# Batch 0 of a fused attention and expert layer enters through a reordered load, projection and store chain

### Which function is being tuned?

```python
def layer(x, w_attn, w_proj, w_router, gate, up, down):    # x: 8 x 512 x 256, f32
    n = layernorm(x)
    q, k, v = split(n @ w_attn)                  # 16 heads of 16 columns
    att = softmax(where(causal, q @ k.T * 0.25, -inf))
    x = x + (att @ v) @ w_proj
    n = layernorm(x).reshape(4096, 256)
    top_w, top_i = top_k(softmax(n @ w_router), 8)          # 64 experts
    top_w = top_w / top_w.sum(-1)
    # each expert takes at most its first 128 tokens, in order
    y = down[e](silu(gate[e](n)) * up[e](n)) for each chosen e
    return x + sum(top_w * y)
```

### What does the change do?

Only the entry of batch 0 is changed. The load of x goes ahead of the weights in one queue, instead of beside them on another. ACT runs a one-column activation at the start. The Q and K jobs 2 and 3 and both V jobs of batch 0 write into four PSUM banks that the scores use later, instead of taking turns in two. SP stores each part as soon as that part is ready, instead of all three of a job when the last is. The first half's Q stack is loaded by ACT's queue, its K stack by SP's. The fill of the stack's rows of ones is written as 32-bit words instead of 16-bit ones. PE waits on the V jobs and on the last remainder of batch 0 where the borrowed banks are next written.

```diff
+        FIRST_BANK = {("qk", 2): 2, ("qk", 3): 3, ("v", 0): 4, ("v", 1): 5}
+        def bank_of(name, k, b):
+            n = BANK.get((name, k), 0)
+            return FIRST_BANK.get((name, k), n) if isinstance(b, int) and b == 0 else n
+        banks = ps_jobs + ps_max[0:2] + ps_exp
...
+        def load_rows(eng, b, par, half, run, side):
+            row, q_slot, k_slot, blocks = run
+            m, st, slot = (1, Ks, k_slot) if side == "K" else (0, Qs, q_slot)
+            h0 = half * H // 2
+            src = parts_d[b, m, half, slot:slot + blocks, :, :, :]
+            eng.dma_start(st[par][row:row + 2 * D * blocks - 1:2, h0:h0 + H // 2, :],
+                          src.rearrange("n d h t -> (n d) h t")).then_inc(s_stk[half], 16)
...
         def _(sp):
+            sp.dma_start(xa[:, :, :], x_v[0]).then_inc(s_xa, 16)
+            sp.dma_start(wqkv[:, :, :], w_attn.rearrange("(a p) n -> p a n", p=P)).then_inc(s_w, 16)
+            sp.dma_start(wp[:, :, :], w_proj.rearrange("(a p) n -> p a n", p=P)).then_inc(s_w, 16)
+            sp.dma_start(wr[:, :, :], w_router.rearrange("(a p) n -> p a n", p=P)).then_inc(s_w, 16)
...
-                def store_parts(b, k):
-                    due(sp, s_p3, 4, b, k + 1)
+                def store_parts(b, k, each=False):
+                    if not each:
+                        due(sp, s_p3, 4, b, k + 1)
                     for n in range(3):
+                        if each:
+                            sp.wait_ge((s_p1, s_p2, s_p3)[n], k + 1)
...
                         if first_batch:
-                            load_stacks(i + 1, (rep + 1) % 2, half, PST // 2 * (half + 1))
+                            load_stacks(0, 0, half, PST // 2 * (half + 1), "K" if half == 0 else "KQ")
...
-                    pool.memset(Ks[1][KROWS:P, :, :], 1.0).then_inc(s_ones[1], 1)
+                    pool.memset(Ks[1][KROWS:P, :, :].bitcast(F32), TWO_ONES).then_inc(s_ones[1], 1)
...
-            act.dma_start(wqkv[:, :, :], w_attn.rearrange("(a p) n -> p a n", p=P)).then_inc(s_w, 16)
-            act.dma_start(wp[:, :, :], w_proj.rearrange("(a p) n -> p a n", p=P)).then_inc(s_w, 16)
-            act.dma_start(wr[:, :, :], w_router.rearrange("(a p) n -> p a n", p=P)).then_inc(s_w, 16)
+            act.wait_ge(s_zero, 1)
+            act.activation(junk[:, 0:1], zeros[:, 0:1], ACT.Identity).then_inc(s_table, 1)
             act.wait_ge(s_vones, 2)
...
+                        if isinstance(i, int) and i == -1 and (p, f) == (6, 0):
+                            act.wait_ge(s_pst, PST // 2)
+                            for run in RUNS:
+                                load_rows(act, 0, 0, 0, run, "Q")
...
+                if isinstance(i, int) and i == 0:
+                    pe.wait_ge(s_rest, 4)
...
                 if isinstance(b, int) and b == 0 and n == 0:
+                    pe.wait_ge(s_v, 2)
                     pe.wait_ge(s_ones[0], 1)
...
-                    dve.memset(Ks[0][KROWS:P, :, :], 1.0).then_inc(s_ones[0], 1)
+                    dve.memset(Ks[0][KROWS:P, :, :].bitcast(F32), TWO_ONES).then_inc(s_ones[0], 1)
```

More of the change, by code:

```diff
@@ L14 @@
+import struct
 from contextlib import ExitStack
@@ L71 @@
 KB_OF_PART = ((0, 3), (1, 2))
+TWO_ONES = struct.unpack("<f", struct.pack("<I", 0x3F803F80))[0]
 WRING = 24
@@ L176, in attention @@
         s_passed = sem("passed")
+        s_table = sem("activation_table_in")
         s_zero = sem("zeros_ready")
@@ L331, in store_parts, with load_stacks @@
                                      part[n][:, k, :]).then_inc(s_pst, 16)
-                def load_stacks(b, par, half, stored):
+                def load_stacks(b, par, half, stored, sides="KQ"):
                     due(sp, s_pst, PST, b, stored, apart=s_passed)
[L335 to L342, removed]
+                    for run in RUNS:
+                        for side in sides:
+                            load_rows(sp, b, par, half, run, side)
+                if on(1) and not (isinstance(i, int) and i <= 0):
                     due(sp, s_xn, TT, i, TT)
@@ L363, in body @@
                     if on(1):
-                        store_parts(i + 1, 2 * half)
-                        store_parts(i + 1, 2 * half + 1)
+                        store_parts(i + 1, 2 * half, first_batch)
+                        store_parts(i + 1, 2 * half + 1, first_batch)
                         if first_batch:
-                            load_stacks(i + 1, (rep + 1) % 2, half, PST // 2 * (half + 1))
+                            load_stacks(0, 0, half, PST // 2 * (half + 1), "K" if half == 0 else "KQ")
                 if on(0):
@@ L488, in take @@
             def take(name, k, b, par):
-                ps_job = ps_jobs[BANK.get(("qk" if name == "part1" else name, k), 0)]
+                ps_job = banks[bank_of("qk" if name == "part1" else name, k, b)]
                 job_a = ps_job[:, :].rearrange("p (a t) -> p a t", a=CC)
@@ L588, in job @@
             def job(name, k, b):
-                ps_job = ps_jobs[BANK[name, k]]
+                ps_job = banks[bank_of(name, k, b)]
                 job_b = ps_job[:, :].bitcast(BF16)
@@ L645, in body @@
             def body(i, rep):
-                last = {BANK[j[2], j[3]]: (j, i - 1) for j in JOBS if there(rep - 1, j[4])}
+                last = {bank_of(j[2], j[3], i - 1 + j[4]): (j, i - 1) for j in JOBS if there(rep - 1, j[4])}
+                if isinstance(i, int) and i == 0:
+                    pe.wait_ge(s_rest, 4)
                 for p in range(PAIRS):
@@ L659, in body @@
                                 continue
-                            bank = BANK[name, k]
+                            bank = bank_of(name, k, i + off)
                             if bank in last:
@@ L765, in take @@
             def take(name, k, b):
-                ps_job = ps_jobs[BANK.get((name, k), 0)]
+                ps_job = banks[bank_of(name, k, b)]
                 if name == "qk":
```

### Where does the old version spend its time?

One profiled execution on the slowest core, in us unless ns is written; L12 is line 12 of the kernel. 1 busy time (PEld: TensorE's weight loads), 2 busy tenths in 40 slices (PEclk: granted clock), 3 DMA queues, 4 the chain that ended last, 5 costly groups with the idle time before them and its releaser, 6 DMA issues. The chain is left out here.

```text
span 775.8 us, 15353 instructions
## 1 busy us (share of the span) xinstructions
PE 611.3 (79%) x4062; PEld 367.3 (47%) x4062; DVE 534.1 (69%) x2184; ACT 385.6 (50%) x816; POOL 350.0 (45%) x538
## 2 busy tenths in 40 slices
PE   2588899899999997999999994852588777777840
PEld 1233444446545544545546452431477655666630
DVE  1477667678889987889989992477277565655530
ACT  2225675576775684676685773521133333333310
POOL 3504343252352351352352431200587888888870
PEclk9967999899999999899999997875599999999985
DMA  3445517228228138128136117530289888855547
GB/s 112 117 129 155 139 47 199 57 89 211 92 84 219 64 108 198 64 84 218 65 114 162 63 37 210 173 126 34 83 201 212 184 186 186 187 93 92 97 66 226
DMA packets 74813, 100.52 MB, mean 130 GB/s; under 512 B 8800, under 2 KB 69216, under 8 KB 71520
## 3 DMA queue, kind: packets, MB, share of 16 engines
q1 hardware_dynamic: 61488, 77.36, 35.1%
q0 software_dynamic: 12288, 18.88, 14.1%
q10 hardware_dynamic: 944, 3.21, 1.3%
HBM read 68.22 MB, written 35.00 MB: 133 GB/s over the span
## 5 line engine op out<-in xcount | busy, mean ns | idle before, releaser
L855 DVE CUSTOM_DVE_ANT_0 junk<-ps_max,causal 128x512 bf16<-128x512 f32 (+3 forms) x512 | 225.8, 484 | 42.6 <-PE ps_max L680 41.3
L449 POOL TENSOR_SCALAR_AFFINE_SELECT pT<-pT 128x256 f32<-128x256 f32 (+1 forms) x320 | 116.4, 372 | 236.2 <-ACT pT L567 233.7
L567 ACT ACTIVATE pT<-ps_exp 128x512 f32<-128x512 f32 x320 | 179.8, 593 | 81.7 <-PE ps_exp L696 80.8
L680 PE MATMUL ps_max<-Ks,Qs 96*128 96x512 bf16 (+3 forms) x512 | 128.5, 316 | 16.6 <-DMA Qs<-parts_d 8.2
L696 PE MATMUL ps_exp<-Qs,Ks 99*128 99x512 bf16 (+3 forms) x512 | 125.3, 308 | 8.3 <-DMA Qs<-npT 7.1
L989 POOL DMA_INDIRECT acc_d<-ys,dst_idx x64 | 101.5, 1586 | 26.3 <-issue 18.4
L711 PE MATMUL ps_pv<-pT,Va 128*32 128x512 f32 (+3 forms) x1024 | 98.4, 456 | 2.6 <-ACT oT L501 2.6
L680 PEld LDWEIGHTS ps_max<-Ks,Qs 96*128 96x128 bf16 x512 | 44.0, 100 | 117.1 <-DVE rowmax L855 50.3
L979 POOL DMA_INDIRECT xe<-table_d,src_idx x64 | 63.3, 989 | 21.0 <-issue 15.2
L1150 PE MATMUL ps_h<-xeT,expert_weights 128*96 128x128 f32 x512 | 71.1, 284 | 0.0
L1033 DVE SCALAR_TENSOR_TENSOR gated<-th,ps_h 96x128 f32<-96x128 f32 x64 | 18.1, 283 | 72.5 <-ACT th L1081 72.5
(11 more groups left out here) (114 smaller groups left out, 976.0 us busy)
## 6 DMA issues: line engine op xcount, KB each, us to landing
parts_d<-part SPq DMA_DIRECT2D x96, 128.0 KB
Ks<-parts_d SPq DMA_DIRECT2D x16, 384.0 KB, 4.3
Qs<-parts_d SPq DMA_DIRECT2D x16, 384.0 KB, 5.3
expert_weights<-in_L_ffn_gate_proj_dram SPq DMA_DIRECT2D x64, 96.0 KB, 2.7
expert_weights<-in_L_ffn_up_proj_dram SPq DMA_DIRECT2D x64, 96.0 KB, 2.8
expert_weights<-in_L_ffn_down_proj_dram SPq DMA_DIRECT2D x64, 96.0 KB, 3.2
table_d<-row SPq DMA_DIRECT2D x8, 640.0 KB, 3.1
xa<-in_L_attn_x_dram SPq DMA_DIRECT2D x8, 512.0 KB, 6.7
```

Of the source, the lines that this page charges most:

```text
L449: pool.affine_select(out=diag, in_=diag, compare_op=ALU.is_ge, fill=0.0, base=0, pattern=[[0, blocks], [1, P]], channel_multiplier=-1)\
L567: act.activation(dst, src, ACT.Exp, scale=SCALE).then_inc(s_exp, 1)
L680: mm = pe.matmul(ps_max[n % MBANKS][:, at:at + w], Qs[par][0:KROWS, h, P * qb:P * qb + P], Ks[par][0:KROWS, h, 0:w], start=True, stop=True)
L855: dve.tensor_tensor_reduce(junk[:, o:o + w], ps_max[n % MBANKS][:, at:at + w], causal[:, T - w:T], 1.0, 0.0, ALU.add, ALU.max, rowmax[:, q ...
```

### What were the times without the change?

| what | value |
|---|---|
| median of 3 runs | 772.94 us (772.51 to 775.43) |
| profiled execution | 777.54 us, span 775.8 us |
| PE busy | 611.3 us, 79% of the span |
| DVE busy | 534.1 us, 69% |
| ACT busy | 385.6 us, 50% |
| POOL busy | 350.0 us, 45% |
| mean granted TensorE clock | 0.916 |
| first score matmul of batch 0 (from the span's start) | 40.60 us |

### What was expected?

One chain for batch 0 bounds the kernel until the first score matmul, PE afterwards; savings of 1.3 + 1.5 + 0.5 + 1.7 + 1.0 = 6.0 us take 772.9 to 767.0 us, between 763.5 and 770.8 us.

### Did it help?

The kernel now needs 0.63% less time.

The changed kernel took 770.06 us (767.36 to 774.31, 12 runs) where the kernel before, run beside it, took 773.2 us (768.8 to 777.57, 12 runs). The ratio is 0.9937, 95% interval 0.9911 to 0.9962, that is 4.9 us faster (2.9 to 6.9 us). The forecast was 767.0 us, or 5.9 us faster.

A forecast was written before the change was run, and what follows sets the result against it.

The forecast's parts named there:

- one chain until the first scores: Entry of batch 0: one chain bounds the kernel until the first score matmul at 40.60 us; PE sets the pace afterwards.
- what this chain saves passes to the end nearly whole: After the entry: its saving shifts everything behind it and the end by nearly the same amount, with no later absorbing wait.
- x landing sooner because it no longer shares with the weights: Head of the entry: x, landing at 7.41 us beside the weights, lands an estimated 1.5 us sooner when loaded alone.
- The table load taken out of the chain: Between shift and norm: the table load of 1.28 us leaves the chain when moved to the start, counted as 1.3 us.
- Four further PSUM banks: Q and K jobs 2 and 3: separate banks end their waiting, bringing ACT's and POOL's parts perhaps 0.5 us forward.
- Parts stored one by one: Stores after job 1: the last goes out by about 27.3 us instead of 28.98, or 1.7 us sooner.
- Stack loads issued from two queues: First half's six stack loads: three per queue save about 1.9 us of issue, of which 1.0 us is counted.
- The reason given in the forecast for halving this term: Stack loads: 1.0 of 1.9 us counted, since transfers are busy and the second half's stores come sooner beside them.
- The forecast's way to a slower time: Granted clock after the entry: two further dips of some 4.3 us give about 775.6 us; chance of slower 0.05.

### Why the prediction came out close, and where its terms were off

The cause of the outcome is the head of the entry, that is, x loaded ahead of the weights and the activation table loaded at the start. With this head and nothing else changed, the kernel took 0.9944 of the time before (0.992 to 0.9968), 4.3 us less; with everything but that head it took 0.9992 (0.9975 to 1.0009), 0.6 us less. The whole change measured 0.9937 (0.9911 to 0.9962), 4.9 us less.

The forecast said that the kernel waits on one chain until the first scores, and that what this chain saves passes to the end nearly whole. The chain was right. That a shift passes on was borne out where the shift was large: with the load of x held back so that the first scores came 9.98 us later, the kernel took 9.4 us more (6.0 to 12.8 us), and with the head alone the first scores came 4.50 us sooner and the time fell by 4.3 us. For smaller ones it was not confirmed: with everything but the head the first scores came 3.10 us sooner in the trace and the time fell by 0.6 us (at most 1.9 us), and with x first but the table load left in the chain they came 2.84 us sooner and the time fell by 0.8 us (from 3.3 us faster to 1.8 us slower). Each of these starts is from one execution, in which the link through the Q and K matmuls alone varies by 1.5 us.

For the whole change, the first scores started 5.11 us sooner, and the time fell by 4.9 us. The forecast of 767.0 us, 5.9 us off the time before, erred by 1.0 us in the change (its terms add up to 6.0 us, which gives 766.9 us), and the forecast of the first scores, 34.6 us, by 0.9 us. Single terms erred by up to 1.6 us, some up and some down, so that the sum came out nearer than its parts: that was luck.

- **x landing sooner because it no longer shares with the weights, estimated at 1.5 us.** Mis-sized: the statistics, the first work on x, started at 4.47 us instead of 7.41 us, 2.94 us sooner. Beside the weights VectorE idled 6.36 us for x, ahead of them 3.42 us, and 3.26 us where this order was the only change. The split of the head into x and table rests on the traces; with x first and the table load left in place the time was 0.999 (0.9957 to 1.0023), which decides nothing by itself.
- **The table load taken out of the chain, 1.3 us.** Right: from the start of the shift, the last step of the statistics, to the start of the norm it took 1.54 us before and 0.26 us after, 1.28 us less. The Trainium skill, on the page "ScalarE: Activation LUTs", section "What ACT_TABLE_LOAD costs", gives 1,283 ns for the load and about 1,380 ns of drain besides for a switch of tables. The trace agrees with the first figure, and the drain shows in no term of this chain.
- **Four further PSUM banks, so that Q and K jobs 2 and 3 (counted from 0) don't wait, 0.5 us.** Wrong: nothing, because there was no such wait. The first half of the stacks needs only jobs 0 and 1, which kept their two banks, and in the kernel before PE ran all sixteen Q and K matmuls from 16.35 us on in one piece. ACT's first part of job 2 followed that of job 1 by 1.71 us in both kernels, and from ACT's first part of job 1 to the start of POOL's part of job 1 it took 2.91 us with two banks and 2.90 us with six. What came sooner was the V jobs, which ACT had taken by 29.45 us, long before the first scores at 35.49 us.
- **Parts stored one by one, each when it is ready, 1.7 us.** Right in mechanism and near in size: from POOL's part of job 1 to the first stack load it took 4.43 us instead of 6.34 us, 1.9 us less. With the stores put together again and all else kept it was 6.42 us.
- **Stack loads issued from two queues, 1.0 us.** Wrong in sign or nothing. From the first load to the first scores the four kernels built on the old entry, with one queue, took 8.76 to 9.19 us, the changed kernel with its second queue taken away 9.02 us, and the three kernels with two queues 8.86 to 9.80 us. The issue was shorter, the transfers were not: in the trace 192 packets of 8 KB ran from 33.27 to 39.74 us before, 6.47 us, and from 27.58 to 34.42 us after, 6.84 us. The last load, a Q run, now landed 7.7 us after its issue instead of 5.5 us, so the time saved in issuing was spent waiting for the transfer.

The landing times, by issue, in the kernel before (size, then us to landing):

```profile
Qs<-parts_d SPq DMA_DIRECT2D x1, 384.0 KB, 4.8
...
Qs<-parts_d SPq DMA_DIRECT2D x1, 128.0 KB, 5.5
```

and in the kernel after:

```profile
Qs<-parts_d ACTq DMA_DIRECT2D x1, 384.0 KB, 6.0
...
Qs<-parts_d ACTq DMA_DIRECT2D x1, 128.0 KB, 7.7
```

The Trainium skill, on the page "DMA: Bandwidth & Descriptors", section "Issuing engines are not separate DMA queues", says that transfers issued by different engines run on the same 16 transfer engines, and that issuing from several saves only the time of issuing. The trace agrees, with 6.84 us for the same 1.57 MB. The reason given in the forecast for halving this term, that the second half's stores would come in beside the loads, was wrong too: their 1 KB packets started at about 33.9 us, when the loads were all but through.

A term was missing: the pace of the first Q and K matmuls, which took 0.41 us off the gain of the first scores in the traced pair. It varies between executions of the same code (see the last section), so it is taken as scatter and not as an effect of the change.

The forecast's way to a slower time, two further dips of the granted clock, did not come: the mean granted clock was 0.919 after and 0.916 before, and in the 20 us after 60 us 0.83 against 0.74. A gain behind the entry is not needed to explain the times: the entry's 5.11 us covers the 4.9 us. From the first scores to the experts' first gather the traced execution after was 5.0 us shorter than that before, but this stretch varied from 500.5 to 506.3 us over all eight traces.

What stays open is how much of a small shift reaches the end. Stores and loads together should bring 1.9 us less about 0.4 us (from the first load to the first scores it took 9.34 us in the mean with two queues and 8.95 us with one); with everything but the head 0.6 us was measured, with an interval from 1.9 us faster to 0.7 us slower. That covers both the whole of it and nothing. For the same reason the times don't say how the 4.3 us of the head divide into x and table. Whether the second queue costs anything is open as well: its spread of 8.86 to 9.80 us overlaps that of one queue. With that queue taken away, the one execution run took 765.4 us, below all twelve of the changed kernel (767.36 to 774.31 us), but 1.25 us of its 1.51 us earlier first scores came from the faster Q and K matmuls.

### What carries over to other kernels?

Where a kernel starts with one chain in which nothing overlaps, put the transfer that the chain waits for ahead of everything that is needed later, and move one-time loads such as the activation table out of the chain: here that head was worth 4.3 us (2.5 to 6.2 us) of 4.9 us. Before adding a second issuing queue, look at how long the transfers themselves take, and at the time from issue to landing: here the transfers took 6.47 us with one queue and 6.84 us with two. When such a shift is small against the spread of the times, lay the chain out as starts in the trace and measure separately, with a large artificial shift, whether a shift arrives at the end; what it shows holds for a shift of that size.

### What did the runs show of the hardware that was not expected?

The first Q and K matmuls after the start ran at half the pace of the later ones: in the kernel after, their weight loads start at 13.13, 13.99 and 14.84 us, about 0.86 us apart, and from 18.16 us on 0.43 us apart. PE had been idle until 9.36 us. Busy time by stretch there (length; busy us of PE, PEld, DVE, ACT and POOL; granted clock; DMA share; GB/s); the number of matmuls that fall into 2 us, wholly or in part, grows from 4 to 6:

```profile
14.00:16.00 2.00, 2.00 (x4) 0.97 (x3) 0.00 (x0) 0.07 (x1) 0.00 (x0) 1.00 0.00 0
18.00:20.00 2.00, 2.00 (x6) 0.89 (x5) 0.59 (x1) 1.11 (x2) 0.02 (x1) 1.00 0.22 62
```

Both rows show a granted clock of 1.00, the 2.4 GHz level. But the clock records in the trace of the kernel after only begin at 18.05 us, with a record at 1.00, and that is where the pace doubles; with the second load queue taken away they begin at 15.56 us, and the first matmul at the full pace starts at 15.62 us. In all eight traces the two lie within 0.4 us of each other. So the 1.00 of the first row stands where the trace has no record; that the clock was at its lower level until then fits the pace, but no row shows it.

The moment of the change of pace moved between executions: the first eight took 6.60 us in the changed kernel, 6.56 us with its stores put together again and 5.37 us with its second load queue taken away, in code that is the same up to there. The Trainium skill, on the page "TensorE: Matmul & The Clock Gate", section "Part 1: The HAM clock gate (the "warmup" mystery)", says that the number of slow first matmuls differs between runs of one kernel; the 6.60 and 5.37 us agree.

The fill of a stack's rows of ones took half the time as 32-bit words, 3.47 us on VectorE instead of 6.88 us, for the same bytes. It lies beside the chain: in the traces below it ended at 31.65 us as 16-bit values, with the first scores at 36.10 us, and at 28.22 us as 32-bit words, with the first scores at 35.49 us. Filled as 16-bit values:

```profile
24.77 6.88 DVE L876 MEMSET Ks<- 32x8192 bf16 x1 [1.76 <-issue]
```

in the kernel before with only x first and the table load early, and as 32-bit words in the kernel after:

```profile
24.75 3.47 DVE L904 MEMSET Ks<- 32x4096 f32 x1 [0.91 <-issue]
```
